# Split projection weights kept in HBM scratch and loaded by chunk, with first loads and zeroing issued in earlier stages

**Profiler page.** One profiled execution on the slowest core, in us unless ns is written; L12 is line 12 of the kernel. 1 busy time (PEld: TensorE's weight loads), 2 busy tenths in 40 slices (PEclk: granted clock), 3 DMA queues, 4 the chain that ended last, 5 costly groups with the idle time before them and its releaser, 6 DMA issues. The chain is left out here.

```text
span 3811.1 us, 153117 instructions
## 1 busy us (share of the span) xinstructions
PE 3382.2 (89%) x61692; PEld 2170.2 (57%) x61692; DVE 2846.1 (75%) x4178; ACT 2281.7 (60%) x4158; POOL 2380.0 (62%) x2203
## 2 busy tenths in 40 slices
PE   4898998998989999985997789999998998999997
PEld 2665666666666666652222466666665666666664
DVE  3888887888888888863231878888888887888883
ACT  3566665666666666652663566666666666666663
POOL 3767677677677677741000768677677667767762
PEclk7999999999999999997998899999999999999998
DMA  3323323333333323310000332333333323323321
GB/s 99 79 69 98 77 71 94 75 77 91 80 80 88 83 67 81 80 51 3 1 1 29 85 75 68 97 78 83 84 77 84 89 69 88 81 74 83 75 72 37
DMA packets 194546, 273.56 MB, mean 72 GB/s; under 512 B 59788, under 2 KB 85640, under 8 KB 192264
## 3 DMA queue, kind: packets, MB, share of 16 engines
q1 hardware_dynamic: 193800, 263.23, 27.1%
HBM read 35.57 MB, written 1.05 MB: 10 GB/s over the span
## 5 line engine op out<-in xcount | busy, mean ns | idle before, releaser
L1066 POOL TENSOR_TENSOR rot<-t 128x512 f32<-128x512 f32 x768 | 975.7, 1274 | 294.8 <-DVE t L925 280.1
L1072 POOL TENSOR_TENSOR qkn<-rot,rn 128x512 f32<-128x512 f32 x768 | 793.1, 1043 | 167.2 <-DVE rn L948 164.6
L924 DVE TENSOR_TENSOR t<-ps,table 128x512 f32<-128x512 f32 x768 | 526.8, 686 | 246.9 <-ACT sq L731 240.6
L1078 POOL TENSOR_TENSOR prob<-prob,rsum 128x512 f32<-128x512 f32 x192 | 295.6, 1540 | 437.9 <-DVE rsum L967 437.9
L510 PE MATMUL ps<-w_hi,in_hi 128*128 128x512 f16 x1152 | 453.4, 394 | 112.6 <-POOL w_lo L1097 87.1
L925 DVE TENSOR_TENSOR t<-ps,table 128x512 f32<-128x512 f32 x768 | 522.6, 680 | 0.0
L731 ACT ACTIVATE sq<-ps 128x512 f32<-128x512 f32 x768 | 445.2, 601 | 106.3 <-PE ps L512 99.7
L578 PE MATMUL sv_all<-pT,arena 64*64 64x32 f32 x24576 | 414.3, 221 | 65.7 <-issue 65.3
L534 PE MATMUL ps<-ident,qkn 128*128 128x128 f32 x3072 | 457.0, 279 | 10.5 <-issue 7.9
L931 DVE TENSOR_REDUCE n<-sq 128x16 f32<-128x1024 f32 x384 | 464.4, 1209 | 0.0
L737 ACT ACTIVATE arena<-ps 128x512 f32<-128x512 f32 x384 | 227.9, 593 | 385.6 <-PE ps L512 384.5
(11 more groups left out here) (123 smaller groups left out, 5199.5 us busy)
## 6 DMA issues: line engine op xcount, KB each, us to landing
arena<-arena SPq DMA_DIRECT2D x1152, 128.0 KB, 2.4
arena<-arena SPq DMA_DIRECT2D x768, 64.0 KB, 2.0
w_stage<-in_L_ffn_Wqkv SPq DMA_DIRECT2D x12, 1536.0 KB, 7.5
wo_sb<-in_L_ffn_Wo SPq DMA_DIRECT2D x12, 512.0 KB, 4.2
xsh<-xs SPq DMA_DIRECT2D x48, 128.0 KB, 2.6
f_in<-xs SPq DMA_DIRECT2D x48, 128.0 KB, 2.2
xsh<-xs SPq DMA_DIRECT2D x48, 127.8 KB, 3.2
f_in<-xs SPq DMA_DIRECT2D x48, 127.8 KB, 2.4
```

The lines of the kernel that those rows point to most:

```text
L924: dve.tensor_tensor(t1[:, b, :].rearrange("p (h d) -> p h d", d=DH), src, cos, ALU.mult)
L1066: pool.tensor_tensor(rot[:, c, :], t1[:, c % 2, :], t2[:, c % 2, :], ALU.add).then_inc(pool_add, 1)
L1072: pool.tensor_tensor(qkn[:, 0, c, :].rearrange("p (h d) -> p h d", d=DH), rot[:, c, :].rearrange("p (h d) -> p h d", d=DH), rn[:, c, :].un ...
```

**Timings so far.**

| | us |
|---|---|
| median of 3 runs | 3800.83 (3794.01 to 3806.34) |
| the profiled execution's own time | 3812.88 |
| its span | 3811.1 |
| PE busy | 3382.2 (89%) |
| DVE busy | 2846.1 (75%) |
| POOL busy | 2380.0 (62%) |
| ACT busy | 2281.7 (60%) |
| mean granted TensorE clock | 0.947 of full |

**Reference program.**

```python
x = x + 0.5 * stack(layernorm(x), weights)          # first pass
x = x + global_attention(layernorm(x))              # 16 heads of 8, sigmoid scores
x = x + 0.5 * stack(layernorm(x), weights)          # second pass, the SAME weights

def stack(x, ...):
    for i in range(6):                              # DEPTH
        t = shift_tokens(x)                         # half of the features moved by one token
        q, k, v = split(t @ Wqkv[i], 3)             # 128 x 3072 weights, 16 heads of 64
        q, k = l2norm(q) * qs[i], l2norm(k) * ks[i] # then rotary tables on both
        x = local_attention(q, k, v) @ Wo[i] + x    # windows of 32 keys back
        x = gated_gelu_ffn(layernorm(shift_tokens(x)), W1[i], b1[i], W2[i], b2[i]) + x
    return x
```

**Patch.** The halves of a layer's weights are made once, in the first stack, a layer ahead, and written to an array in HBM (`w_split`). Both stacks load them from there.

- `w_hi` and `w_lo` become two halves of one tile `w_pair`. In the first stack, ACT and POOL make chunk c of the next layer into a small double buffer `split`, one chunk a step over six steps (the four tiles of the third batch, the first two of the fourth); the scaling moves to the second batch. SP stores each chunk (256 KB, in rows of 1 KB) after the window rows of its tile.
- In the last tile of a layer (both stacks) SP waits for PE's last use of chunk 0, 1, 2, 3 in turn and loads the next layer's pair of halves for it (256 KB each), all ahead of that tile's window rows; the values' pair (512 KB) is loaded after them. PE's five waits in the first tile are for these loads (`pair_loaded`). For the very first layer PE still waits for `pool_wlo`, and its pair is stored whole by SP (`store_first`) in its first tile.
- The second stack makes no halves and loads no raw Wqkv.
- Start of the first stack: raw Wqkv, scales, Wo and FFN weights of layer 0 are issued at the end of the initial block's loads; ACT's and POOL's work on them (`first_high`, `first_low`, all six chunks and all four tables) is appended to the first norm stage. Start of the second stack: scales, all five pairs, Wo, FFN weights are issued in the global attention's block, and the four tables made there.
- The zeroing for the global attention (`zero_stores`) is appended to POOL's stream of the first stack, behind its last `f_diag` and a wait for the last tile's outputs.

```diff
+        w_pair = sb("w_pair", [P, 2, 3 * INNER], F16)
+        w_hi, w_lo = w_pair[:, 0, :], w_pair[:, 1, :]
+        split = sb("split", [P, 2, 2, CH], F16)
+        w_split = nc.dram_tensor("w_split", (DEPTH, P, 2, 3 * INNER), F16, kind="Internal").ap()
...
+        def load_pair(sp, l, c):
+            cols = slice(c * CH, (c + 1) * CH) if c < 4 else slice(2 * INNER, 3 * INNER)
+            sp.dma_start(w_pair[:, :, cols], w_split[bass.ds(l, 1), :, :, cols].rearrange("a p k n -> p (a k) n")).then_inc(pair_loaded[c], 16)
...
+        def first_high(act):
+            for i in range(4):
+                scale_w(act, 0, i)
+            for c in range(6):
+                act.wait_ge(act_wst, layer_done(0, 3, 4))
+                act.activation(w_hi[:, c * CH:(c + 1) * CH], w_stage[:, c * CH:(c + 1) * CH], ACT.Copy).then_inc(act_whi, 1)
+
+        def first_low(pool):
+            scale_table(pool, 0, 0)
+            for c in range(6):
+                pool.wait_ge(act_whi, layer_done(0, c, 6))
+                pool.tensor_tensor(w_lo[:, c * CH:(c + 1) * CH], w_stage[:, c * CH:(c + 1) * CH],
+                                   w_hi[:, c * CH:(c + 1) * CH], ALU.subtract).then_inc(pool_wlo, 1)
+            for s in range(1, TILES):
+                scale_table(pool, 0, s)
...
                 sp.dma_start(sel[:, :, :, :], sel_in).then_inc(loaded, 16)
+                stage_weights(sp, 0)
+                load_scales(sp, 0)
+                load_out_weights(sp, 0)
+                load_ffn_weights(sp, 0)
...
+                def store_split(l, L, c):
+                    wait_apart(sp, pool_wlo, layer_done(L, c, 6))
+                    sp.dma_start(w_split[bass.ds(l, 1), :, :, c * CH:(c + 1) * CH].rearrange("a p k n -> p (a k) n"),
+                                 split[:, c % 2, :, :]).then_inc(split_stored[c % 2], 16)
+                def load_pairs(l, L, T, cs):
+                    for c in cs:
+                        if c < 4:
+                            wait_apart(sp, pe_qk, tile_done(T, c, 4))
+                        else:
+                            wait_apart(sp, pe_v, tile_done(T, 1, 2))
+                        load_pair(sp, l, c)
...
+                        if half == 0:
+                            for c in range(6):
+                                after[2 + c // 4].append((c % 4, lambda c=c: store_split(l + 1, L + 1, c)))
+                            after[3].append((2, lambda: split_complete(L + 1)))
...
+                        after[3].append((2.5, lambda: load_pairs(l + 1, L + 1, T_end, range(4))))
+                        after[3].append((3, lambda: load_pairs(l + 1, L + 1, T_end, (4,))))
...
+                def weights_ready(L, first, c):
+                    if first and half == 0:
+                        pe.wait_ge(pool_wlo, layer_done(0, c if c < 4 else 5, 6))
+                    else:
+                        pe.wait_ge(pair_loaded[c], L * 16)
...
+                def high_w(L, c):
                     act.wait_ge(act_wst, layer_done(L, 3, 4))
+                    act.wait_ge(split_stored[c % 2], 48 * L + 16 * (c // 2))
+                    act.activation(split[:, c % 2, 0, :], w_stage[:, c * CH:(c + 1) * CH], ACT.Copy).then_inc(act_whi, 1)
...
+                if half == 0:
+                    pool.wait_ge(pe_pv, tile_done(B_LAST * TILES + TILES - 1))
+                    zero_stores(pool)
...
-        norm_block(False, True)
+        norm_block(False, True, first_high, first_low)
```

More of the change, by code:

```diff
@@ L238, in build @@
         w_loaded = lsem("w_loaded", 16)
+        split_stored = [lsem(f"split_stored{i}", 48) for i in range(2)]
+        first_stored = sem("first_stored")
+        pair_loaded = [sem(f"pair_loaded{c}") for c in range(5)]
         f_loaded = lsem("f_loaded", 0)
@@ L472, in batch @@
                     for s in range(TILES):
+                        for at, load in extra:
+                            if at == s - 0.5:
+                                load()
                         window_rows(B, s)
@@ L639, in step @@
                     f1, f2 = span.batch(1), span.batch(2)
+                    first = span.i == 0
                     if now:
@@ L825, in step @@
                     f1, f2 = span.batch(1), span.batch(2)
-                    def ahead(c):
-                        if L_next is not None and s == 3:
-                            high_w(L_next, T, (c,))
                     if now:
                         squares(T, 0)
-                    ahead(0)
                     if s == 3 and f1:
@@ L861, in step @@
                         squares(T, 3)
-                    ahead(3)
                     if one:
@@ new lines, in layer @@
+                def layer(L, first, last):
+                    L_next = None if half or last else L + 1
+                    B = L * BATCHES
+                    body(Span(0) if first else STEADY, B, L if first else L - 1, 1)
+                    body(Span(1) if first else STEADY, B + 1, L if first else L - 1, 0, L_next)
+                    body(STEADY, B + 2, L, 1, None, L_next, 0)
+                    body(STEADY, B + 3, L, None if last else 0, None, L_next, 4)
+                high_in(B_FIRST, 0)
@@ L1120, in step @@
                     f1 = span.batch(1)
-                    ahead = L_next is not None and s == 3
                     if now:
@@ L1127, in step @@
                         add(T, 1)
-                    if L is not None and s == 0:
-                        low_w(L, 4)
-                        low_w(L, 5)
                     if now:
@@ L1155, in step, with body, layer @@
                         low_in(B + 1, q_next)
-                def body(span, B, q_next, L=None, L_next=None):
+                def body(span, B, q_next, L_next=None, L_split=None, c_first=0):
                     for s in range(TILES):
-                        step(span, L, B, q_next, s, L_next)
+                        c = c_first + s
+                        step(span, B, q_next, s, L_next, L_split, c if L_split is not None and c < 6 else None)
+                def layer(L, first, last):
+                    L_next = None if last else L + 1
+                    L_split = None if half else L_next
+                    B = L * BATCHES
+                    body(Span(0) if first else STEADY, B, 1)
+                    body(Span(1) if first else STEADY, B + 1, 0)
+                    body(STEADY, B + 2, 1, None, L_split, 0)
+                    body(STEADY, B + 3, None if last else 0, L_next, L_split, 4)
@@ L1227, in global_attention, with _ @@
             with nc.Block() as block:
+                @block.sync
+                def _(sp):
+                    load_scales(sp, 0)
+                    for c in range(5):
+                        load_pair(sp, 0, c)
+                    load_out_weights(sp, 0)
+                    load_ffn_weights(sp, 0)
                 @block.gpsimd
                 def _(pool):
[L1230 to L1236 removed]
+                    for s in range(TILES):
+                        scale_table(pool, DEPTH, s)
                 @block.tensor
```

227 lines of the change are left out of this document (106 added, 121 removed).

**Outcome.** The edit saved 1.3% of the run time.

The kernel after takes 3750.7 us (median of 4 runs, 3740.3 to 3757.5), the kernel before, timed beside it, 3802.8 (3794.0 to 3806.3): ratio 0.9867, 95% interval 0.9847 to 0.9886, so 43 to 58 us less. Forecast was 3757, range 3735 to 3781.

What follows compares the result with a forecast made beforehand. PE was taken to bound ordinary tiles, so only stage starts and layer boundaries could pay. Terms summed to -43.6 us: 3812.9 profiled to 3769.3, or 3757 against the timed median 3800.8, range 3735 to 3781.

Steps and rivals of the forecast that it cites:

- Start of stack 0: PE's first projection at 52.0 instead of 62.75 us, less slower weight issues and port waits: -9.0 us, bounds -6 to -12.
- Rival D: First stack's start gains nothing because the initial block and norm stage grow by what it loses: 3766 us, chance 0.05.
- the term of -7: Alternative for the first stack's start if DVE loses 4.5 us waiting for the port pair it shares with POOL.
- Start of stack 1: Second stack's weights already loaded, so PE starts at 2085.9 instead of 2103.58 us: -17.6, bounds -16 to -19.
- Start of the global attention: POOL's zeroing moved earlier, so PE no longer waits for it there: -9.0 us, bounds -8 to -11.
- First tiles: Both stacks' first tiles: no wait for the last low half, DVE's rotary limits next: 2 x -1.2 us, bounds 0 to -5.
- Boundaries without a branch: Two layer boundaries lose the waits for POOL's low halves: 2 x -4.3 = -8.6 us, bounds -4.6 to -10.
- The tie: At a layer boundary without a branch, the values' pair lands at 324.7 us, values could start at 324.3.
- Boundaries with a branch: Eight layer boundaries: PE's taken branch hides the low half, so removing it gains nothing: 0 us, bounds 0 to -10.
- rival A: Waits at taken branches really were POOL's, so eight gaps of about 3.8 us go: 3727 us, chance 0.08.
- Steady tiles: Ordinary tiles: moved work is covered, but added DMA traffic may delay instruction fetches: +3 us, bounds -5 to +15.
- Rival C: New traffic starves PE's instruction fetches in layers' last tiles and the first stack: slower, about 3814 us, chance 0.04.

Runs made afterwards that it cites:

- run 1: Kernel after, with the second stack again loading the next layer's raw Wqkv, unused, where the first stack now loads it: 3761.2 us, ratio 0.9877 to the kernel before.
- run 4: Kernel after without the stores of the halves of layers 1 to 5 to the scratch array; every layer loads layer 0's: 3746.4 us, ratio 0.9834 to the kernel before.
- run 10: Kernel after with four of five register instructions put back into PE's loop body, same work and transfers: 3769.0 us, ratio 0.9916 to the kernel before.
- run 2: Kernel after with ACT and POOL also doing the scaling and halves in the second stack, on stale data, stored nowhere: 3753.3 us, ratio 0.9856 to the kernel before.

**Why the prediction was right, and where it was not.**

- **Start of stack 0** (-9.0, bounds -6 to -12): -5.9. Rival D's mechanism in part. SP was through at 26.1 and not at 24.9, and I had counted the 4 us of a later norm stage but not that idle PE would run it at 1.2 GHz (2.7 us more): POOL's power began 7.8 later where I said 4.0. The six low halves took 8.51, not 6.8: POOL was through at 51.5 where I had 46.2, and that set SP's first issue at 51.96. DVE's products took 5.88 where a norm stage without POOL beside them has 2.50 (the row below), but DVE was through at 48.6, so this lay off the path. My 1.2 for both stands against POOL's 1.7. The sum kept to the right chain: SP's first issue to PE's start is 4.9, I had 4.8. The Trainium skill ("SBUF — State Buffer", SBUF: two separate sides) calls the shared port pair of VectorE and GpSimd an exclusive lock for a whole instruction; 5.88 against 2.50 agrees with it, and the 3.4 lost are of the size of the 4.5 that I estimated there. But the term of -7 that I put beside it doesn't follow from my own sum (10.7 - 0.5 - 4.5 = 5.7), and DVE's loss isn't what the start waited for.

```profile
2067.55 2.50 DVE L418 TENSOR_TENSOR sq<-ident,rall 128x512 f32<-128x512 f32 x4 [3.01 <-POOL rall L441]
```

- **Start of stack 1** (-17.6): 22.57 us from SP's first issue to PE's projection became 4.87, -17.7. **Start of the global attention** (-9.0): PE's wait 12.06 became 3.09, -9.0. The stretch that holds both fell 32.2, 5.5 more, at a mean granted clock of 0.92 instead of 0.89.
- **First tiles** (2 x -1.2): 12.56 to 11.05 in both, -1.5, limited by DVE's rotary as forecast.
- **Boundaries without a branch** (2 x -4.3): last tile and first tile together 35.15 to 30.86 in stack 0, 35.15 to 30.75 in stack 1: -4.3 and -4.4. The tie came out at 0.24 us.
- **Boundaries with a branch** (0): last tile (of layers 1 to 4) and first tile (of layers 2 to 5) together -0.5 each in stack 1 (37.4 to 36.9), +1.2 each in stack 0 (38.6 to 39.7), +2.6 for all eight. Rows 9 were right against the releaser in rows 10, and rival A fell. Not foreseen: SP is late behind the window rows, issues the pairs just at the branch, and the branch then lasts longer: 3.7 to 4.5 us became 4.5 to 6.1.
- **Steady tiles** (+3, bounds -5 to +15): this step failed. What is left for it, once first tiles and all boundaries are taken off, is about +16 in stack 0 and -34 in stack 1, -18 in all, outside its bounds. "The loads and stores share the rings with instruction fetches" (the trace lists the fetches as a queue of their own, q8, on the same DMA engines) was priced for the traffic added, not for the 1.5 MB per layer that goes from stack 1 (14 to 17 us), and I did not think of PE's own code: the changed waits make the loop body five instructions shorter, and four of them put back cost stack 1 17 us in one trace. Rival C's sign, "issue" waits up by tens of us, didn't come: outside the branches they went from 181 to 173 us. In stack 0 the raw load stands one tile later; tile 1 gains 2.5 us and tile 3 loses 2.6, as in run 1. There the packet starts 10.8 to 11.8 us into the tile where it was 9.4 to 9.6, and PE's wait for it grew from 0.8-1.4 us to 2.6-3.4:

```profile
1192.20:1208.80 16.60, 15.42 (x318) 10.21 (x317) 14.54 (x22) 9.97 (x19) 13.15 (x13) 1.00 0.34 85
```

```profile
1192.00:1212.70 20.70, 17.82 (x318) 11.47 (x317) 15.13 (x22) 10.01 (x19) 14.74 (x15) 0.84 0.56 160
```

  (Tile 3 of layer 4, before and after.) Tile 9 of stack 0 loses as much, and its cause is open: not the stores (run 4), and with the four instructions put back it is still 19.8 (run 10). PE waits 0.37 us there for ACT's turned q, which the new half on ACT delays, as the forecast had it "at worst"; run 2 put the half, and with it this wait, into tile 9 of stack 1, which then took 20.1 where the kernel after has 19.6 and 19.9. So the half isn't all of it.
- **The sum.** The terms at the starts and boundaries came to -5.9 - 17.7 - 9.0 - 3.0 - 8.7 + 2.6 = -41.7 in the traces, where I had said -46.6. The steady term missed by 21 the other way, the stretch between the stacks by 5.5; against that the medians moved 14 less than the traces, and so 3757 still lies within 7 us of 3750.7. The forecast was right by its certain terms (stack 1's start and the global attention) and, in the rest, by luck: misses of opposite sign.
- **Slips that changed little.** The values' pair was to be there at 324.7 where 320.0 + 4.2 is 324.2; eight waits out of 28 us are 3.5 each and not 3.8; 256 KB is a quarter of a tile's window rows (6 x 128 + 4 x 64 KB) and not a fifth.

**What to carry to other kernels.**

When PE is the bound and its program streams through a loop, look at waits put down to "issue" before and after: they move when DMA traffic moves and when the number of instructions in front of them changes, here by some 17 us each in single traces of one stack, and a change's own gain is judged only with that taken out (put the same count of instructions back). Keep big early loads away from tiles whose waits are "issue", and SP's loads away from a taken branch (about 1 us each here). A block that gets longer before an idle PE costs twice, since PE may come out of it at 1.2 GHz.

**What the runs showed of the hardware.**

- A taken branch of PE took 3.7 to 4.5 us with about 125 KB of other traffic beside it and 4.5 to 6.1 with 460 to 840 KB.
- PE's waits on instructions are not hidden in dense matmul code: 1 to 2 us each, moved by four register instructions. The Trainium skill ("Runtime: NRT & Kernel Launch", Instruction fetch mechanics) calls the cost of crossing a 16 KiB block of instructions "mostly hidden". It is not so here: in the kernel after, the two largest such lines hold 140 us (73.3 and 66.8), and waits of this kind end 1.2 to 2.0 us behind a 16 KB instruction packet (113 of the 115 over 0.8 us).
- A 1.5 MB load beside such a packet put its start off by 3 us and left its length as it was.
- One issue of a 0.5 us kind took SP 4.46 us behind a 1.5 MB load.
- Cutting the raw load's rows of 12 KB to 2 KB changed nothing in the kernel's time (ratio 0.9998).
